# Decoder layer on one core: the first batch's cross-attention keys and queries prepared inside the linear attention, shared buffers, and earlier loads of expert numbers

### What does this kernel compute?

```python
def reference(x, ctx_768, mask, ...):      # x 4x512x256, ctx 4x1024x192
    x = x + linear_attention(layernorm(x), Wq, Wk, Wv, Wo, Kq, Kk)   # 16 heads, feature maps of 128, causal
    x = x + cross_attention(layernorm(x), ctx_768, mask, Wq, Wk, Wv, Wo)
    x = x + experts(layernorm(x), ...)     # and a closing normalisation
    return x

def cross_attention(x, context, mask, Wq, Wk, Wv, Wo):               # 16 heads of 16
    q, k, v = heads(x @ Wq), heads(context @ Wk), heads(context @ Wv)
    scores = einsum('bhid,bhjd->bhij', q, k) * 16 ** -0.5
    scores = where(mask, scores, -big)
    return (softmax(scores) @ v) @ Wo

def experts(x, ...):                       # 8 experts, each token goes to its best 2
    topw, topi = top_k(softmax(x @ gate_w), 2)
    h = gelu(layernorm(x @ w1[e] + b1[e]) * g[e] + b[e])
    return layernorm(sum over e of combine * (h @ w2[e] + b2[e]) + x)
```

### Which lines change?

The loads, transposes, products, splits, stores and loads back of batch 0's keys are placed in the last chunk of batch 0 of the linear attention; those of its queries in the third chunk of the last batch, with the statistics of x gathered after each chunk and the mask's rows computed in chunks of batch 0. The splits are done by GpSimd there. So that ks and qs can exist during the linear attention, some of its own buffers (raw weights, the diagonal feature weights, the query features) become views of the halves that batch 1 uses later. In the cross attention, the context transposes and the value products of batch 0 stand between its scores by token, from the fifth on. In the experts stage, TensorE and VectorE read the older slot's expert number earlier in the program. Several semaphores are merged. The diff, cut to its core:

```diff
-        w_raw = sb("w_raw", [P, 2, KD, H * HD])
-        k_diag = sb("k_diag", [P, 2, H // 2, P])
-        w_t = sb("w_t", [P, 2, 4, P])
+        dead = ks[:, 1].rearrange("p h n -> p (h n)").bitcast(F32)
+        w_raw = dead[:, 0:4096].rearrange("p (m k n) -> p m k n", m=2, k=KD)
+        k_diag = dead[:, 4096:6144].rearrange("p (m j n) -> p m j n", m=2, j=H // 2)
+        w_t = dead[:, 6144:7168].rearrange("p (r i n) -> p r i n", r=2, i=4)
...
+        m_row = qs[:, 0, 0:4, :].rearrange("p h n -> p (h n)").bitcast(U8).rearrange("p (b m) -> p b m", b=B)
+        k_aug = ks[:, 0, 0:B, :]
+        k_parts = qs[:, 0, 4:16, :].rearrange("p (s c m) n -> p s c m n", s=2, c=3)
+        cx = dead[:, 0:1536].rearrange("p (j c) -> p j c", j=JT)
+        cT = dead[0:CS, 1536:3584].rearrange("c (s n) -> c s n", s=2)
+        ck_raw = dead[0:CS, 3584:4096].rearrange("p (s n) -> p s n", s=2)
+        ck = dead[0:CS, 4096:4608].rearrange("p (s n) -> p s n", s=2)
+        whole = [dead[:, 4608 + 512 * i:5120 + 512 * i] for i in range(4)]
+        rest = dead[:, 6656:7168]
+        cq_raw = dead[:, 7168:7680].rearrange("p (k n) -> p k n", k=KD)
+        cq = dead[:, 7680:8192].rearrange("p (k n) -> p k n", k=KD)
+        q_parts = ks[:, 1, 0:3, :].rearrange("p h n -> p (h n)").rearrange("p (c m n) -> p c m n", c=3, m=2)
+        x1n = dead[:, 1536:2560].rearrange("p (t d) -> p t d", t=TB)
+        x1T = dead[:, 2560:3584].rearrange("p (k n) -> p k n", k=KD)
...
+        K_STEPS = [("cT", i) for i in range(4)] + [("k", i) for i in range(4)]
+        Q_STEPS = [("xT", i) for i in range(4)] + [("q", i) for i in range(4)]
+
+        def prepares(b, c):
+
+            if isinstance(b, int) and (b, c) == (0, TB - 1):
+                return K_STEPS, 0
+            if isinstance(b, int) and (b, c) == (B - 1, 2):
+                return Q_STEPS, len(K_STEPS)
+            return None
 
...
+                sp.dma_start(m_row.rearrange("p b m -> p (b m)"),
+                             on.rearrange("b m -> (b m)").unsqueeze(0).broadcast_to([P, B * M])).then_inc(s_on, 16)
+
+                sp.wait_ge(w_tr, ROUNDS)
+                sp.wait_ge(w_mm, ROUNDS)
+                sp.dma_start(cx, ctx_in[0].rearrange("(j p) c -> p j c", p=P)).then_inc(s_c, 16)
+                sp.dma_start(ck_raw, Ck.rearrange("(s p) n -> p s n", p=CS)).then_inc(s_c, 16)
+                sp.dma_start(cq_raw, Cq.rearrange("(k p) n -> p k n", p=P)).then_inc(s_c, 16)
+
+                for b in range(B):
+                    sp.wait_ge(s_aug, b + 1)
+                    sp.dma_start(aug_scr[b], k_aug[AUG:KR, b]).then_inc(scr_stored, 16)
+                sp.wait_ge(scr_stored, 16 * B)
+                sp.dma_start(ks[AUG:KR, 0], aug_scr[0].unsqueeze(1).broadcast_to([4, XH, M])).then_inc(first_loaded, 16)
+                for half_of in range(2):
+                    now = slice(512 * half_of, 512 * half_of + 512)
+                    sp.wait_ge(split_done, 2 * half_of + 2)
+                    for c in range(3):
+                        sp.dma_start(k_scr[0, c].rearrange("(m p) n -> p m n", p=P)[:, :, now],
+                                     k_parts[:, half_of, c]).then_inc(scr_stored, 16)
+                    sp.wait_ge(scr_stored, 16 * B + 48 * (half_of + 1))
+                    for at, n in K_RUNS:
+                        sp.dma_start(ks[XD * at:XD * (at + n), 0, :, now],
+                                     k_scr[0, 0:n].rearrange("c (d h) n -> (c d) h n", d=XD)[:, :, now]
+                                     ).then_inc(first_loaded, 16)
+                sp.wait_ge(s_aug, B + 1)
+                sp.dma_start(qs[AUG:KR, 0], q_aug[AUG:KR, :].unsqueeze(1).broadcast_to([4, XH, L])).then_inc(first_loaded, 16)
+                sp.wait_ge(split_done, 6)
+                for c in range(3):
+                    sp.dma_start(q_scr[0, c].rearrange("(m p) n -> p m n", p=P), q_parts[:, c]).then_inc(scr_stored, 16)
+                sp.wait_ge(scr_stored, 16 * B + 144)
+                for s, pair in enumerate(PAIRS):
+                    sp.dma_start(qs[XD * s:XD * s + XD, 0], q_scr[0, pair[0]].rearrange("(d h) n -> d h n", d=XD)
+                                 ).then_inc(first_loaded, 16)
+                sp.wait_ge(first_loaded, 16 * (2 * len(K_RUNS) + len(PAIRS) + 2))
 
...
+                pool.wait_ge(s_c, 48)
+                for s in range(2):
+                    nc.gpsimd.tensor_copy(ck[:, s, :].rearrange("p (d h) -> p d h", h=XH),
+                                          ck_raw[:, s, :].rearrange("p (h d) -> p d h", h=XH)).then_inc(c_turned, 1)
+                for k in range(KD):
+                    nc.gpsimd.tensor_copy(cq[:, k, :].rearrange("p (d h) -> p d h", h=XH),
+                                          cq_raw[:, k, :].rearrange("p (h d) -> p d h", h=XH)).then_inc(c_turned, 1)
+
+                own = Chain(pool, s_split)
+
+                def split(value, part, i):
+
+                    wait(pool, split_done, i)
+                    own.did(nc.gpsimd.tensor_tensor(part[0], value, zero[:, :].broadcast_to([P, 512]), ALU.add))
+                    own.wait()
+                    own.did(nc.gpsimd.tensor_tensor(rest, value, part[0], ALU.subtract))
+                    own.wait()
+                    own.did(nc.gpsimd.tensor_tensor(part[1], rest, zero[:, :].broadcast_to([P, 512]), ALU.add))
+                    own.wait()
+                    nc.gpsimd.tensor_tensor(part[2], rest, part[1], ALU.subtract).then_inc(split_done, 1)
+
+                def split_k(i):
+                    wait(pool, prep_copied, K_STEPS.index(("k", i)) + 1)
+                    split(whole[i], [k_parts[:, i // 2, c, i % 2, :] for c in range(3)], i)
+
+                def split_q(m):
+                    wait(pool, prep_copied, len(K_STEPS) + Q_STEPS.index(("q", 2 * m + 1)) + 1)
+                    split(whole[m], [q_parts[:, c, m, :] for c in range(3)], 4 + m)
+
                 def batch(b, last):
                     for c in range(TB):
+                        if last and c == 1:
+                            pool.wait_ge(x1_norm, 1)
+                            nc.gpsimd.tensor_tensor(rstd1[:, 0:T - TB], rstd1[:, 0:T - TB],
+                                                    half[:, 0:1].broadcast_to([P, T - TB]), ALU.pow).then_inc(x1_norm, 1)
                         if not (last and c == TB - 1):
                             scale(1, TB * b + c + 1, (c + 1) % 2)
+                        if prepares(b, c) and b == 0:
+                            split_k(0)
+                            split_k(1)
                         if not (last and c >= TB - 2):
                             scale(0, TB * b + c + 2, c % 2)
+                        if prepares(b, c) and b == 0:
+                            split_k(2)
+                            split_k(3)
+                        if last and c == 2:
+                            split_q(0)
+                            split_q(1)
 
...
+                def prepare(steps, before, place):
+
+                    kind, i = steps[place]
+                    n = before + place
+                    wait(pe, prep_copied, n)
+                    if kind == "cT":
+                        wait(pe, s_upd, 12)
+                        pe.wait_ge(s_c, 48)
+                        for q in range(4):
+                            j, s = 2 * i + q // 2, q % 2
+                            ins = pe.transpose(pD[0:CS, P * q:P * q + P], cx[:, j, CS * s:CS * s + CS], ident[:, :])
+                    elif kind == "k":
+                        pe.wait_ge(c_turned, 2)
+                        half_of, m = i // 2, i % 2
+                        for s in range(2):
+                            ins = pe.matmul(pD[:, :], ck[:, s, P * m:P * m + P],
+                                            cT[:, s, 512 * half_of:512 * half_of + 512], start=(s == 0), stop=(s == 1))
+                    elif kind == "xT":
+                        pe.wait_ge(xT_ready, T)
+                        wait(pe, x1_norm, 2 + i + 1)
+                        for k in range(KD):
+                            ins = pe.transpose(x_ps[:, P * k:P * k + P], x1n[:, i, P * k:P * k + P], ident[:, :])
+                    else:
+                        pe.wait_ge(c_turned, 2 + KD)
+                        m, two = i // 2, i % 2
+                        for k in range(KD):
+                            ins = pe.matmul(x_ps, cq[:, k, P * m:P * m + P], x1T[:, k, D * two:D * two + D],
+                                            start=(k == 0), stop=(k == KD - 1))
+                    ins.then_inc(prep_filled, 1)
+
...
+                        prep = prepares(b, c)
                         for g in range(G):
                             if g == G - 1 and has2:
                                 x_transposes(t + 2)
@@ -340,9 +499,13 @@
                                     project_v(t + 1, g - 2, 1 - par)
                             if g < G - 1:
                                 chunk_scores(t, g + 1)
```

(258 more changed lines are left out.)

161 lines of the change are left out of this document (71 added, 90 removed).

### What did one profiled run look like?

The page is one execution under the profiler, slowest core; times in us unless marked ns, Lnnn a source line. Parts: engine busy times, 40 slices in busy tenths (PEclk is TensorE's granted clock), DMA queues, the critical chain, the costliest instruction groups (busy, mean ns, idle before and its releaser), DMA issues. The chain is left out here.

```text
span 1402.2 us, 21352 instructions
## 1 busy us (share of the span) xinstructions
PE 1238.2 (88%) x6678; PEld 742.9 (53%) x6679; DVE 986.9 (70%) x1769; ACT 629.1 (45%) x1174; POOL 279.6 (20%) x224
## 2 busy tenths in 40 slices
PE   6699999999999996769999999899999724999976
PEld 4478777877787776413343343334333212666655
DVE  3787787778788773677778768666888166666646
ACT  4233333333333332217677757665877621433432
POOL 1322222222222221001200200120000023555540
PEclk9899999999999999759999999999999966999998
DMA  5000000000000000562810660173130070111125
GB/s 195 0 1 1 1 1 1 1 2 1 1 1 1 1 0 25 147 129 50 153 25 7 110 116 1 30 121 60 58 124 1 0 219 19 58 60 54 58 74 155
DMA packets 61367, 72.39 MB, mean 52 GB/s; under 512 B 14472, under 2 KB 52744, under 8 KB 60632
## 3 DMA queue, kind: packets, MB, share of 16 engines
q1 hardware_dynamic: 53064, 56.58, 17.3%
q0 software_dynamic: 3792, 10.36, 2.4%
q10 hardware_dynamic: 4416, 4.20, 0.9%
HBM read 52.08 MB, written 18.78 MB: 51 GB/s over the span
## 5 line engine op out<-in xcount | busy, mean ns | idle before, releaser
L1318 DVE TENSOR_REDUCE neg_max<-pS 128x1 f32<-128x1024 f32 x256 | 306.8, 1220 | 72.1 <-PE pS L1025 70.3
L1178 ACT ACTIVATE pt<-pR 128x512 f32<-128x512 f32 x512 | 287.4, 601 | 101.9 <-PE pR L1047 95.2
L1047 PE MATMUL pR<-qs,ks 100*128 100x512 bf16 (+1 forms) x512 | 188.6, 386 | 9.0 <-issue 4.2
L1025 PE MATMUL pS<-ks,qs 100*128 (+1 forms) x512 | 162.2, 401 | 11.2 <-DMA qs<-q_scr 5.7
L1059 PE MATMUL b_pO<-pt,b_v 128*32 128x512 f32 x1024 | 137.3, 608 | 3.3 <-ACT pt L1178 2.7
L1047 PEld LDWEIGHTS pR<-qs,ks 100*128 100x128 bf16 (+1 forms) x512 | 49.3, 98 | 155.2 <-issue 75.7
L232 PE MATMUL pP<-w_feat,a_xT 128*128 128x512 f32 x256 | 123.1, 606 | 2.7 <-DVE kf L488 1.5
L171 POOL TENSOR_TENSOR kf<-kf,fsum 128x2048 f32<-128x2048 f32 x16 | 57.9, 3620 | 215.6 <-DVE fsum L498 215.6
L171 POOL TENSOR_TENSOR qf<-qf,fsum 128x2048 f32<-128x2048 f32 x16 | 58.8, 3673 | 184.7 <-DVE fsum L498 184.7
L290 PE MATMUL pO<-v,am 128*128 128x96 f32 x512 | 91.2, 275 | 0.0
L406 ACT COPY qfT<-pT 128x512 f32<-128x512 f32 x64 | 37.0, 579 | 116.0 <-PE pT L258 116.0
(11 more groups left out here) (295 smaller groups left out, 2136.1 us busy)
## 6 DMA issues: line engine op xcount, KB each, us to landing
k_scr<-parts SPq DMA_DIRECT2D x24, 256.0 KB, 2.8
qs<-q_scr SPq DMA_DIRECT2D x18, 256.0 KB
ks<-k_scr SPq DMA_DIRECT2D x6, 768.0 KB
ks<-in_L_ffn_w_dram SPq DMA_DIRECT2D x2, 2048.0 KB, 9.9
ks<-in_L_ffn_w_dram SPq DMA_DIRECT2D x4, 1024.0 KB, 11.4
c_y<-y_rows SPq DMA_DIRECT2D x16, 256.0 KB, 3.2
cx<-in_ctx_dram SPq DMA_DIRECT2D x4, 768.0 KB, 9.6
q_scr<-parts SPq DMA_DIRECT2D x12, 256.0 KB, 2.6
```

Source lines behind the costliest of these rows:

```text
L1025: ins = pe.matmul(pS1[:, slot, 512 * half:512 * half + 512], qs[0:KR, bass.ds(par, 1), h, P * t:P * t + P].rearrange("r a n -> r (a n)"), ...
L1047: pe.matmul(ring[bank], ks[0:KR, bass.ds(par, 1), h, P * j:P * j + P].rearrange("r a n -> r (a n)"), qs[0:KR, bass.ds(par, 1), h, :].rearr ...
L1178: nc.scalar.activation(pt[:, j % 2, i, :], ring[bank], ACT.Exp).then_inc(exp_done, 1)
L1318: nc.vector.tensor_reduce(neg_max[:, hg % 2, u // G, u % G:u % G + 1], pS1[:, u % 2, :], AX_X, ALU.max, negate=True).then_inc(max_done, 1)
```

### What were the times without the change?

| | us |
|---|---|
| median of 3 runs | 1402.81 |
| lowest, highest | 1402.61, 1403.64 |
| the profiled execution's own time | 1404.3 |
| its span | 1402.2 |

### What did the forecast say?

TensorE was taken to bound the linear attention, VectorE the first maxima. Seam -47, maxima +7, linear attention +20 and expert loop -4 sum to -24 us: 1378.8 us, likeliest 1378, range 1365 to 1391.

### Faster or slower?

The edit saved 2.3% of the run time.

The changed kernel took 1368.66 us (median of 4 runs, 1367.95 to 1371.21), against 1402.71 us before: 34.0 us less, a ratio of 0.9765 with a 95% interval of 0.9751 to 0.978. The profiled execution's span is 1366.9 us, 35.3 us less than before.

The account below looks back on a forecast made before the run.

Parts of the forecast that it names:

- the expert loop: Experts stage: earlier register loads should return about 4 us, from 4.9 us TensorE waits for issue ahead of down products.
- The gap at the seam: Between last linear-attention residual and first cross-attention maximum: about 50 us removed, some 3 us remaining, so a gain of 47.
- The work is paid in full on a saturated engine: Linear attention: batch 0's moved key and query work lengthens it by 20 us, as TensorE is busy 127.5 of 130.
- waits on the single bank: Linear attention: waits between the inserted steps for batch 0's keys and queries add about 3 us.
- 1 of VectorE: Linear attention: VectorE, busy 103 of 130 us, mostly absorbs mask rows and statistics, costing 1 us.
- the price of the turns: Linear attention: transposes of batch 0's keys cost 3.8 us and those of its queries 1 us of TensorE time.
- The products: Linear attention: batch 0's four key products cost 7.2 us of TensorE time, paid in full.
- Context turns and value products beside the maxima: First maximum to first exponential: 3.8 us of turns and 7.2 of products mostly fit beside VectorE's maxima; 7 us charged.
- the feared case: Inserted steps and first scores at half clock add 11 us, with in-order TensorE waits 20 more: 1410 us; slower 0.03.

### Why was the prediction right, with one term much too small?

The time fell by 34 us (1402.7 to 1368.7) for two reasons that add up. The main one is the seam between linear and cross attention, where a gap of 50.2 us closed to 2.8 and 24.2 us were paid for it under the linear attention and beside the maxima: with the rest of the change and the expert numbers loaded late as before, the kernel took 1379.9 us, 22.8 less than before. The second is the earlier load of the expert numbers: put alone into the kernel before, it gave 1387.0 us, 15.6 less, and with it taken out of the changed kernel the time rose by 11.2. (The two sum to 38.4; each carries an interval of about 5 us to either side, and the marks in the trace sum to the 35.3 us by which the spans differ.) The forecast of 24 us was 10 too small, and nearly all of that is one term, the expert loop.

**The gap at the seam: right.** It was forecast that 47 us between the last residual of the linear attention and the first maximum of the cross attention would go, as they held only the preparation, splitting, storing and reloading of batch 0's keys and queries. The gap went from 50.2 to 2.8 us. All stores and loads found room under the linear attention: the first score was issued 2.2 us after the last residual started, on a wait for the identity (b_ident_h) and for no DMA.

```profile
577.12 0.30 ACT L1336 CAST b_ident_h<-b_ident 128x128 bf16<-128x128 f32 x1 [5.67 <-POOL b_ident L57]
...
577.47 1.43 PE L1236 MATMUL pS<-ks,qs 100*128 100x512 bf16 x4 [2.25 <-ACT b_ident_h L1336]
```

**The work is paid in full on a saturated engine: right, though the terms were misplaced.** It was forecast that the linear attention would grow by 20 us: 15.6 of TensorE work, 3 of waits on the single bank, 1 of VectorE. It grew by 19.4. By the intervals from one residual to the next, the chunk with the keys grew by 8.3 us, the one with the queries by 3.5, the two chunks with the mask's rows by 2.0 and 1.2, one chunk of the loop by 2.5 (a wait of VectorE whose cause stays open, below), and the others by 0.3 or less each. So the keys and queries cost 11.8 us and not 18.6, and 7.6 came elsewhere, where 1 was forecast. Two slips cancelled, which is luck. Of the 7.6, 2.0 are shown to be VectorE's work; 2.5 are open, and that the rest is VectorE's too is argued from where it stands.

The keys and queries were priced too high for two reasons. The waits on the single bank did not come: the longest wait of TensorE in the chunk with the keys is 0.28 us. And the price of the turns, 1.9 us for eight transposes, was read from rows at half clock. There the granted clock was 0.50 and a step of four transposes started every 0.85 us; under the linear attention it was 1.00, and the next instruction starts 0.44 us after such a step. Before, then after (stretches: busy us and instructions by engine, then the granted clock, the DMA share and GB/s), then the steps in the timeline of after:

```profile
563.30:567.00 3.70, 3.62 (x16) 3.08 (x16) 1.99 (x6) 1.98 (x5) 1.33 (x3) 0.50 0.59 196
```

```profile
163.50:164.20 0.70, 0.70 (x9) 0.70 (x8) 0.42 (x1) 0.00 (x0) 0.70 (x1) 1.00 0.00 0
```

```profile
162.62 1.13 PE L395 MATMUL pA<-qfT,kfT 128*128 128x128 f32 x8 [0.28 <-DVE am L704]
163.58 0.60 PE L450 MATMUL pD<-a_ident,ks 128*96 128x128 f32 x4
164.02 0.36 PE L416 MATMUL pO<-state,qfT 128*128 128x96 f32 x2
...
186.46 1.91 PE L455 MATMUL pD<-ks 96*128 96x512 f32 x4
```

The products were priced right: with the key products made twice, the chunk grew by another 6.9 us, from 37.7 to 44.5, where 7.2 were forecast for them, and the kernel took 1375.0 us. So of the 8.3 us the products are 6.9 and the turns about 1.5, where 3.8 were forecast. That VectorE, busy for 103 of 130 us, does not absorb all that it is given was measured as well: with four maxima over the mask cut to 64 positions, 4.0 us less for VectorE, the chunk that held them went from 34.6 back to 32.6 us.

**Context turns and value products beside the maxima: right in sign and kind, a little too high.** 7 us were charged, 4.8 were paid. In the changed kernel VectorE waits 0.9 us ahead of each of four maxima, as a value product (1.89 us) goes between two scores, so that they start 2.16 us apart where one takes 1.23; one wait of 0.48 us beside the turns and a copy of 0.43 us ahead of the next group's maxima are most of the rest. The granted clock from the first maximum to the first exponential was 0.78 on average, against 0.50 before, so the feared case, these steps at half clock throughout, did not come.

```profile
590.02 1.23 DVE L1480 TENSOR_REDUCE neg_max<-pS 128x1 f32<-128x1024 f32 x1 [0.88 <-PE pS L1236]
...
591.99 1.89 PE L1192 MATMUL pR<-b_wv,cT 96*128 96x256 f32 x8
592.19 1.23 DVE L1480 TENSOR_REDUCE neg_max<-pS 128x1 f32<-128x1024 f32 x1 [0.94 <-PE pS L1236]
```

**The expert loop: the step that missed.** It was forecast that the earlier loads would return 4 us, which was the idle time of TensorE ahead of the down products put down to issue (4.9 us). The loop became 14.3 us shorter. That row saw about a third of the cost. The register loads delayed what was behind them in two ways that the idle time of matmuls does not add up. One is on TensorE itself: the weight loads ahead of the down products had 17.6 us of idle before them, of which 5.8 were left after, while only 5.3 and 0.0 show for the matmuls. The groups by line, before (1187 to 1352 us), then after (1165 to 1316 us):

```profile
L1734 PEld LDWEIGHTS c_pY<-ks,c_hT 128*128 128x128 f32 x288 | 51.8, 189 | 17.6 <-issue 11.5
...
L2005 DVE TENSOR_SCALAR c_to_now<-c_to_rows 128x1 int32 (+1 forms) x36 | 5.5, 154 | 24.7 <-issue 15.6 <-DMA y_rows<-c_ys,c_to_now 9.1
```

```profile
L1900 PEld LDWEIGHTS c_pY<-ks,c_hT 128*128 128x128 f32 x288 | 51.9, 190 | 5.8 <-issue 0.2
...
L2174 DVE TENSOR_SCALAR c_to_now<-c_to_rows 128x1 int32 (+1 forms) x36 | 5.5, 153 | 15.9 <-DMA y_rows<-c_ys,c_to_now 15.8
```

The same two stretches as a whole (busy us by engine, TensorE's matmuls first, then the granted clock, the DMA share and GB/s), before, then after:

```profile
1187.00:1352.00 165.00, 159.37 (x653) 103.58 (x652) 110.66 (x325) 64.98 (x183) 91.52 (x107) 1.00 0.18 57
```

```profile
1165.00:1316.00 151.00, 150.37 (x651) 102.55 (x650) 107.25 (x325) 65.29 (x184) 91.73 (x107) 1.00 0.20 61
```

TensorE counts as busy 9.0 us less for nearly the same work (653 and 651 instructions), so most of the gain stood before as busy time and not as idle time.

The Trainium skill, "Perfetto Trace Analysis", section "Summary: the profiler window per engine type", states that the end reported for a TensorE instruction is an estimate. The rows here agree with that: the same 288 down products were 71.5 us "busy" before and 68.2 after, with the same shapes and a granted clock of 1.00 both times. The other way is VectorE: it loaded the older slot's number between the two halves of its work for a slot, with 15.6 us put down to issue there, and normalised the next tile later, and TensorE turns that tile. Not all of the 15.6 came back, as part of that time now goes to a wait for a DMA (9.1 before, 15.8 after): the idle time at that place fell by 8.8 us. The runs with one engine's load early put prices on both: 6.9 us less with TensorE's alone (1395.7 us), 5.7 less with VectorE's alone (1396.9), 15.6 less with both (1387.0). In the steady part of the loop a slot took 4.585 us before, 4.34 and 4.39 with one, and 4.20 with both. The length of a slot, from one bias addition to the next, would have been the thing to compare: TensorE's work for a slot is about 4.1 us (from start to start in the changed kernel, 1.71 us for the up products, 0.44 and 0.22 for the transposes of h and x, 1.73 for the down products), so about 0.5 us of the 4.585, 19 us over 39 slots, was open to whatever shortened the chain.

**What stays open.** In the changed kernel, VectorE waits 4.8 us for nothing that the profile names at the start of the second pass of the linear attention's loop; in the kernel before it does not. Moving the statistics out of that loop left it as it was (a wait of 5.0 us, and 34.4 us for the chunk against 32.0 before). What merging the semaphores and sharing the buffers cost or gave was not measured apart from the rest. How the worth of the loads splits is known only to a few us: 15.6, 11.2, or 12.6 as the sum of the two engines alone.

### What carries over to other kernels?

A preparation that ends in a store and a reload, and that nothing overlaps at the head of a stage, is worth moving under the stage before it even where the engine there is full: the engine's own time is paid in full (here 12 us of it, and 19 with what came beside it, for 47 of gap), the latencies of DMA, copies and joins are not. In a software-pipelined loop, price a register load by the length of one period and by all engines that take part, not by the idle time ahead of the matmuls: here 4.9 us of such idle time stood for 11 to 16 us. Look up the granted clock of the rows from which a price is taken: here a step of four transposes was read at 0.50 and took half as long where it went, at 1.00.

### What did the runs show of the hardware?

- At the start of the second pass of the linear attention's loop, VectorE waited 4.5 to 5.0 us in the four kernels with the changed first stage, and not at all in the four with the old one. The wait in the timeline of after, and the matmuls that ran at half clock soon behind it (windows of two us: busy us and instructions by engine, then the granted TensorE clock, the DMA share and GB/s):

```profile
331.50 0.69 DVE L704 TENSOR_TENSOR am<-pA,a_causal 128x512 f32<-128x512 f32 x1 [4.79 <-issue]
```

```profile
333.00:335.00 2.00, 0.47 (x5) 0.28 (x3) 1.97 (x4) 0.26 (x1) 0.00 (x0) 1.00 0.00 0
335.00:337.00 2.00, 1.77 (x10) 1.77 (x11) 1.93 (x7) 0.80 (x1) 0.00 (x0) 0.66 0.00 0
337.00:339.00 2.00, 2.00 (x11) 2.00 (x11) 1.97 (x4) 0.20 (x1) 0.00 (x0) 0.50 0.00 0
```

  TensorE was busy for 0.47 of 2 us, waiting for VectorE, and was then granted 0.5, which is 1.2 GHz, for some 3 us. The half clock is hardly what makes the chunk longer: in the one execution with the statistics moved out of the loop TensorE was busy for 0.24 of 2 us at this place, the granted clock stayed at 1.00, and the chunk still took 34.4 us, against 34.6. The DMA view of 326 to 332 us has two packets, both of the instruction queue. The Trainium skill, "Runtime: NRT & Kernel Launch", section "Instruction fetch mechanics", states that a taken branch to a target outside what is held stalls the engine until the target is fetched. The wait and the packets fit that, but no run here moved the loop's instructions, so it is not shown.
